# First expert's weights, b2, pads and block tables in the last graph stage, and a norm split in two

**Profiler page.** How to read it: one execution, slowest core, us unless ns; L and a number is a source line. 1 busy time by engine, 2 the same in 40 slices (tenths; PEclk the granted TensorE clock), 3 DMA queues, 4 the chain that set the end, 5 groups by cost and what they waited for, 6 DMA issues and landing times. The chain is left out here.

```text
span 1177.4 us, 24685 instructions
## 1 busy us (share of the span) xinstructions
PE 1032.2 (88%) x8618; PEld 990.9 (84%) x8619; DVE 687.3 (58%) x1798; ACT 527.6 (45%) x1259; POOL 307.0 (26%) x342
## 2 busy tenths in 40 slices
PE   1635999999999999999999989972899999999997
PEld 1325899998989999899999989961899999999997
DVE  6987566656566665756666553123455555555554
ACT  4631344353433435344342523212466666665664
POOL 6130000202011020211202021021356565546633
PEclk9857899999999999999999999555899999999999
DMA  7431000101011010101101010005736672745712
GB/s 250 120 125 44 1 20 9 46 1 45 4 42 37 10 45 1 45 8 38 42 5 45 1 36 18 11 22 171 197 74 154 179 195 36 185 102 123 184 33 36
DMA packets 66316, 80.75 MB, mean 69 GB/s; under 512 B 9334, under 2 KB 57824, under 8 KB 66108
## 3 DMA queue, kind: packets, MB, share of 16 engines
q1 hardware_dynamic: 40924, 48.87, 13.8%
q0 software_dynamic: 25312, 30.80, 12.0%
HBM read 58.16 MB, written 22.37 MB: 68 GB/s over the span
## 5 line engine op out<-in xcount | busy, mean ns | idle before, releaser
L210 PE MATMUL bank<-hTh,w_ihh 128*128 128x250 f32 (+1 forms) x624 | 193.9, 311 | 4.4 <-DVE hTl L1549 4.3
L674 POOL DMA_INDIRECT rows_d<-rows,posu x50 | 64.4, 1288 | 458.7 <-DVE posu L1527 367.1
L212 PE MATMUL bank<-hTh,w_ihl 128*128 128x250 f32 (+1 forms) x624 | 180.8, 290 | 0.0
L211 PE MATMUL bank<-hTl,w_ihh 128*128 128x250 f32 (+1 forms) x624 | 180.6, 289 | 0.0
L2022 DVE TENSOR_TENSOR gTl<-bank,gTh 128x256 fp32r<-128x256 f32 x224 | 94.8, 423 | 139.5 <-ACT gTh L1884 133.4
L722 ACT ACTIVATE counts<-bank 128x450 f16<-128x450 f32 x175 | 95.7, 548 | 133.7 <-PE bank L882 127.7
L882 PE MATMUL bank<-oh_k,oh_a 125*128 125x225 f16 x1050 | 139.0, 270 | 16.8 <-DVE oh_k L1235 16.8
L892 PE MATMUL bank<-counts,xn 128*128 128x250 f16 (+1 forms) x1300 | 149.8, 268 | 2.3 <-issue 2.3
L1235 DVE TENSOR_TENSOR oh_k<-iota_row,k_tab 125x1356 f16<-125x1356 f16 x175 | 149.9, 856 | 0.0
L1878 ACT ACTIVATE bank<-bank,colsT 128x256 f32<-128x256 f32 x224 | 100.1, 447 | 102.0 <-PE bank L212 81.1
L210 PE MATMUL bank<-xTh,w1h 128*128 128x256 f32 x448 | 129.6, 289 | 10.9 <-POOLq L1793 4.5
(11 more groups left out here) (245 smaller groups left out, 2244.8 us busy)
## 6 DMA issues: line engine op xcount, KB each, us to landing
raw_e<-in_L_ffn_W SPq DMA_DIRECT2D x32, 512.0 KB, 6.5
x_blk<-rows_d SPq DMA_DIRECT2D x29, 260.0 KB
w1h<-in_L_ffn_W POOLq DMA_DIRECT2D x7, 1024.0 KB, 9.3
w2h<-in_L_ffn_W POOLq DMA_DIRECT2D x7, 1024.0 KB, 11.8
raw<-in_L_gnn_W_ih SPq DMA_DIRECT2D x6, 512.0 KB, 3.7
xn_row<-xn_d SPq DMA_DIRECT2D x12, 250.0 KB
x_row<-in_x SPq DMA_DIRECT2D x12, 250.0 KB
out<-x SPq DMA_DIRECT2D x12, 250.0 KB
```

Source lines behind the costliest of these rows:

```text
L210: nc.tensor.matmul(out, lh, rh, start=start, stop=False)
L211: nc.tensor.matmul(out, lh, rl, start=False, stop=False)
L212: return nc.tensor.matmul(out, ll, rh, start=False, stop=stop)
L674: pool.indirect_dma_start(out=rows_d, out_offset=bass.IndirectOffsetOnAxis(ap=posu[:, u, c:c + 1], axis=0), in_=rows[:, u, :], in_offset=N ...
```

**Timings so far.**

| what | value |
|---|---|
| median of 3 runs | 1179.6 us (1178.98 to 1179.61) |
| the profiled execution | 1178.95 us, span 1177.4 us |
| mean granted TensorE clock | 0.937 of 2.4 GHz |
| PE busy | 1032.2 us (88%) |
| VectorE (DVE) busy | 687.3 us (58%) |
| ScalarE (ACT) busy | 527.6 us (45%) |
| GpSimd (POOL) busy | 307.0 us (26%) |

**Computes.**

```python
xn = _layernorm(x)
agg = segment_sum(xn[src], dst)                      # [3125, 256]
h = relu(agg @ W_rel + b_rel + xn @ W_root)          # [3125, 512]
i, f, g, o = split(h @ W_ih.T + b_ih + b_hh, 4)      # f is not used
out = (sigmoid(o) * tanh(sigmoid(i) * tanh(g))) @ W_fc + b_fc
x = x + out + mix(xn)                                # mix: per head, xn @ (k.T v / N) + xn

t = _layernorm(x)                                    # first norm
probs = softmax(t @ Wr + br); top_p, top_idx = top_k(probs, 2)
weights = top_p / top_p.sum(-1)
tn = (t - mean(t)) * rsqrt(var(t) + 1e-5)            # second norm
xe = tn[None] * ln_g[:, None] + ln_b[:, None]        # 8 experts, FF = 1024
y = gelu(xe @ W1 + b1) @ W2 + b2
x = x + sum over the two experts of weights * y
```

**Patch.** The first expert's raw weights, their high and low parts, b2, the pad, the tables and their helpers get a place of their own (class First) that is shared with tensors of the graph part which the last aggregation is the last to read (xn16, counts, the one-hot rings and tables moved to the front of the memory for it). Behind the last aggregation SyncE loads the raw weights and b2; in the last stage ScalarE makes a quarter of the high parts ahead of each of the four groups of gates, and VectorE the low part of that quarter ahead of each cell. GpSimd makes the pad and the constants behind the last full stage's rows, ahead of the last rows' norms. VectorE makes the tables behind the last placement, SyncE stores the first expert's pad at the end of the graph block, and ScalarE loads its Gelu table there. The expert part begins with the first block of rows. Apart from that, in each stage the second norm (part 1 of normalise) is moved from ahead of the low parts of agg to behind the low parts of h.

```diff
+class First:
+
+
+    def __init__(self, m_, tag):
+        self.raw = m_.sbuf(tag + "raw_e0", [P, 4, RAW], F32)
+        self.w1 = [m_.sbuf(f"{tag}w1{q}0", [P, KC, FF], F32R) for q in "hl"]
+        self.w2 = [m_.sbuf(f"{tag}w2{q}0", [P, MC, DIM], F32R) for q in "hl"]
+        self.b2_b = m_.sbuf(tag + "b2_b", [P, EXPERTS * DIM], F32)
...
+def load_expert(eng, W1, W2, raw, e, signal):
+    for j in range(4):
+        if j < 2:
+            of = W1[bass.ds(e, 1), j * P:(j + 1) * P, :].rearrange("e p n -> p (e n)")
+            to = raw[:, j, :]
+        else:
+            r = (j - 2) * 4 * P
+            of = W2[bass.ds(e, 1), r:r + 4 * P, :].rearrange("e (m p) n -> p (e m) n", p=P)
+            to = raw[:, j, :].rearrange("p (m n) -> p m n", m=4)
+        eng.dma_start(to, of).then_inc(signal, 16)
+
+
+def fill_end(eng, first, rows_d, e, stored):
+    end = eng.value_load(first.tabi[0:1, K_END + e:K_END + e + 1], min_val=e * CAP,
+                         max_val=e * CAP + NODES)
+    eng.dma_start(rows_d[bass.ds(end, SLOTS), :].rearrange("(h p) f -> p h f", p=P),
+                  first.pad[:, :, :]).then_inc(stored, 16)
...
+        with ExitStack() as first:
+            fe = keep.first = First(Memory(nc, first), "e0_")
         m = Memory(nc, ctx)
+        xn16 = m.sbuf("xn16", [P, 2, SRC_BLOCKS, DIM], F16)
+        counts = m.sbuf("counts", [P, 2, SRC_BLOCKS, PADDED], F16)
+        a_tab = m.sbuf("a_tab", [PART, WINDOWS * PARTS, 2], F16)
+        k_tab = m.sbuf("k_tab", [PART, WINDOWS * PARTS, 2], F16)
+        oh_a = m.sbuf("oh_a", [PART, RING, SLICES, P], F16)
+        oh_k = m.sbuf("oh_k", [PART, RING, SLICES, KEYS + 1], F16)
...
                     load_rows(s.g + 1, 1 - s.parity, s.build_tiles)
+                else:
+
+                    sp.wait_ge(agg_ready, GROUPS)
+                    load_expert(sp, W1, W2, fe.raw, 0, keep.ld_raw_e[0])
+                    sp.dma_start(fe.b2_b[:, :], b2.rearrange("e n -> (e n)").unsqueeze(
+                        0).broadcast_to([P, EXPERTS * DIM])).then_inc(keep.ld_b2, 16)
...
+            sp.wait_ge(keep.tab_ready, 1)
+            sp.wait_ge(keep.moe_const, 1)
+            fill_end(sp, fe, rows_d, 0, keep.st_pad0)
...
+            pool.wait_ge(agg_ready, GROUPS)
+            last = Steps(pool, last_step)
+            g_.iota(fe.ecap[:, :], pattern=[[CAP, EXPERTS]], base=0, channel_multiplier=0,
+                    allow_small_or_imprecise_dtypes=True)
+            g_.iota(fe.steps[:, :], pattern=[[SLOTS, MORE]], base=SLOTS, channel_multiplier=0,
+                    allow_small_or_imprecise_dtypes=True)
+            g_.iota(fe.numbers[:, :], pattern=[[1, LIST]], base=0, channel_multiplier=0,
+                    allow_small_or_imprecise_dtypes=True)
+            last.did(g_.memset(fe.pad[:, :, :], 0.0))
+            last.settle()
+            g_.iota(fe.pad[:, :, DIM:DIM + 1], pattern=[[P, SUB], [0, 1]], base=NODES,
+                    channel_multiplier=1,
+                    allow_small_or_imprecise_dtypes=True).then_inc(keep.moe_const, 1)
             route(None, GROUPS - 1, 0, TILES - FULL_GROUPS * TPG)
...
                 def gates(j):
+                    if not s.build_tiles:
+
+                        act.wait_ge(agg_ready, GROUPS)
+                        act.wait_ge(keep.ld_raw_e[0], 64)
+                        a_.activation(fe.weights(j)[0], fe.raw[:, j, :], ACT.Copy).then_inc(
+                            keep.w_hi0, 1)
                     for q, f in enumerate((ACT.Sigmoid, ACT.Tanh, ACT.Sigmoid)):
...
             weights(GROUPS - 1, end.tiles)
+            a_.activation(fe.spare[:, :], ident[0:1, 0:1], ACT.Gelu)
...
-            def normalise(r, parity, tiles, st):
+            def normalise(r, parity, tiles, st, part):
...
-                moments(lambda u: x2[:, parity, u, :], 0)
-                for u in range(tiles):
-                    ins = v_.tensor_scalar(t_row[:, u, :], x2[:, parity, u, :], mv2[:, u, 0:1],
-                                           rs2[:, 1, u:u + 1], ALU.subtract, ALU.mult)
-                ins.then_inc(t_ready, 1)
+                if part == 0:
+                    moments(lambda u: x2[:, parity, u, :], 0)
+                    for u in range(tiles):
+                        ins = v_.tensor_scalar(t_row[:, u, :], x2[:, parity, u, :],
+                                               mv2[:, u, 0:1], rs2[:, 1, u:u + 1],
+                                               ALU.subtract, ALU.mult)
+                    ins.then_inc(t_ready, 1)
+                    return
                 dve.wait_ge(t_ready, r + 1)
                 moments(lambda u: t_row[:, u, :], 1)
...
                 if s.routes:
-                    normalise(r, 1 - s.parity, TPG, st)
+                    normalise(r, 1 - s.parity, TPG, st, 0)
                 late(s, 0)
                 dve.wait_ge(agg_hi, s.g + 1)
                 for k in range(KC):
@@ -1548,10 +1638,17 @@
                     dve.wait_ge(h_hi, s.g * HC + i + 1)
                     v_.tensor_tensor(hT[1][:, i, 0:n], h32[:, i % 2, 0:n], hT[0][:, i, 0:n],
                                      ALU.subtract).then_inc(h_lo, 1)
+                if s.routes:
+                    normalise(r, 1 - s.parity, TPG, st, 1)
 
                 def cell_out(j):
                     if j < HC - 1:
                         late(s, j + 1)
+                    if not s.build_tiles:
+                        dve.wait_ge(keep.w_hi0, j + 1)
+                        hi, lo = fe.weights(j)
+                        v_.tensor_tensor(lo, fe.raw[:, j, :], hi, ALU.subtract).then_inc(
+                            keep.w_lo, 1)
                     ui, ug, uo = (Use(s, f"{q}{j}") for q in "igo")
...
-            normalise(GROUPS - 1, 0, end.tiles, st)
+            normalise(GROUPS - 1, 0, end.tiles, st, 0)
+            normalise(GROUPS - 1, 0, end.tiles, st, 1)
             choose(end, GROUPS - 1, end.tiles, st)
             place(end, GROUPS - 1, end.tiles, st)
 
+            dve.wait_ge(keep.moe_const, 1)
+            me = Steps(dve, tab_step)
+            E, tabf = EXPERTS, fe.tabf
+            blk, base_, end_ = (tabf[:, a:a + n] for a, n in (
+                (K_BLK, E), (K_BASE, E + 1), (K_END, E)))
+            exp = tabf[:, K_EXP:K_EXP + LIST]
+            me.did(v_.tensor_copy(end_, carry[0:1, :]))
...
+            v_.tensor_copy(fe.tabi[:, :], tabf[:, :]).then_inc(keep.tab_ready, 1)
...
-            load_raw(0, 0)
-            sp.wait_ge(tab_ready, 1)
-            sp.wait_ge(moe_const, 1)
-
-            def fill(e, stored):
-                end = look(sp, K_END + e, e * CAP, e * CAP + NODES)
-                sp.dma_start(rows_d[bass.ds(end, SLOTS), :].rearrange("(h p) f -> p h f", p=P),
-                             pad[:, :, :]).then_inc(stored, 16)
-
-            fill(0, st_pad0)
             sp.wait_ge(st_pad0, 16)
...
-                fill(e, st_pad)
-            sp.dma_start(b2_b[:, :], b2.rearrange("e n -> (e n)").unsqueeze(0).broadcast_to(
-                [P, EXPERTS * DIM])).then_inc(ld_b2, 16)
+                fill_end(sp, fe, rows_d, e, st_pad)
...
-            act.wait_ge(ld_raw_e[0], 64)
-            for j in range(4):
-                if j == 2:
-                    act.wait_ge(tab_ready, 1)
-                    take_x(0)
-                    split_x(0)
-                a_.activation(first_weights(j)[0], raw[:, 0, j, :], ACT.Copy).then_inc(w_hi0, 1)
+            act.wait_ge(tab_ready, 1)
+            take_x(0)
+            split_x(0)
...
             take_meta(0)
-            dve.wait_ge(ld_raw_e[0], 64)
-            for j in range(4):
-                if j == 2:
-                    split_x(0)
-                dve.wait_ge(w_hi0, j + 1)
-                hi, lo = first_weights(j)
-                v_.tensor_tensor(lo, raw[:, 0, j, :], hi, ALU.subtract).then_inc(w_lo, 1)
+            split_x(0)
             dve.wait_ge(ld_b2, 16)
+            dve.wait_ge(e_col_ready, 1)
```

More of the change, by code:

```diff
@@ L189, in program @@
                       for i in range(8)]
+        keep.tab_ready, keep.moe_const, keep.st_pad0, keep.ld_b2, keep.w_hi0, keep.w_lo = (
+            sem(n) for n in ("moe_tab", "moe_const", "st_pad0", "ld_b2", "w_hi0", "w_lo"))
+        keep.ld_raw_e = [sem(f"ld_raw_e{p}") for p in range(2)]
         gnn_phase(nc, sem, keep, xn_d, sums_d, rows_d, out, x, src, dst, W_rel, b_rel, W_root,
                   W_ih, b_ih, b_hh, W_fc, b_fc, kln_w, kln_b, vln_w, vln_b, Wr, br, ln_g, ln_b,
-                  b1)
+                  b1, W1, W2, b2)
         moe_phase(nc, sem, keep, rows_d, spare_d, W1, W2, b2, out)
@@ L203, in sbuf, with weights @@
         return self.stack.enter_context(self.nc.sbuf_tensor(name, shape, dt))
+SUB = SLOTS // P
+LIST = MAXBLK + NODES // SLOTS + 2
+K_BLK, K_BASE, K_END, K_EXP = 0, EXPERTS, 2 * EXPERTS + 1, 3 * EXPERTS + 1
+MORE = NODES // SLOTS
+class First:
[4 more added lines that the diff above has]
+        self.b2_b = m_.sbuf(tag + "b2_b", [P, EXPERTS * DIM], F32)
```

(141 more changed lines are left out.)

**Predicted.** TensorE was taken to bound the graph stages, and a chain of small steps the way to the experts; 13.5 + 1.6 + 14.7 + 13.8 = 43.6 us won gave 1136 us, range 1126 to 1154.

**Outcome.** Change in run time: -3.4%.

| | before | after |
|---|---|---|
| median | 1179.61 us (4 runs, 1178.98 to 1181.73) | 1138.38 us (4 runs, 1135.61 to 1145.87) |
| ratio | | 0.9657, 95% interval 0.961 to 0.9705 |
| span of the profiled execution | 1177.4 us | 1137.0 us |
| mean granted clock of TensorE there | 0.937 | 0.957 |

The change makes the kernel 41.2 us faster (1179.61 - 1138.38); the two profiled spans differ by 40.4 us.

A forecast was written before the change was run, and what follows sets the result against it.

The forecast's parts named there:

- Waits on the low parts of agg: Graph stages: with the second norm moved, nearly all of TensorE's 13.8 us wait over 12 stages is won, 13.5 us.
- a dip of the clock: Behind the 3.1 us wait: TensorE's 3 us at 0.50 clock does not recur, giving back 1.6 us.
- The cell products' slack: Each stage: about 3.3 us of VectorE's norm work fits behind the low parts of h, where cell products have slack.
- The clock in the last stage: Last stage: without the waits no clock fall, so about 39.5 us becomes about 25, counted as 14.7 us won.
- The step to the experts: Between graph part and experts: earlier loads, tables and pads shorten a chain of small steps, 13.8 us won in sum.
- the earlier first block: Start of the expert part: first rows of x_blk issued after about 0.6 us instead of 8.9, 8.2 us won.
- the wait on b2: Ahead of the expert part's second layer: the 4.5 us wait that hangs on b2 goes.
- a second stretch at half clock: Expert part, 829 to 833.8 us: the stretch at 0.50 goes with the wait before the second layer, 2.3 us won.
- GpSimd's constants: Ahead of the last rs: GpSimd's pad work now stands in front of it, 1.2 us lost.
- The slower ending: Full stages: cell products 2.8 us later hold TensorE's banks, 31 us lost against 27 won, 1183 us; slower had chance 0.04.

**Why the prediction was right on the total, and where its terms were off.**

It forecast 1136 us (range 1126 to 1154) and 1138.4 us came, but by a sum whose misses partly cancelled: the waits were worth 3.9 us more than forecast, one step of the way to the experts 1.8 less, and losses of 5.0 and 1.2 us were not in it. That the total came so near is in part luck.

**Main cause.** The larger part of the gain is the second norm, moved behind the low parts of h, alone worth 34.6 us (1181.2 to 1146.6 us when nothing else was changed). TensorE had waited for the low parts of agg in twelve stages, 13.8 us in all, because VectorE did both norms first. Without the second norm ahead of them they are ready before TensorE needs them, and all twelve waits are gone. With the waits goes what they did to the clock: before the change it fell to 1.2 GHz behind the last of them (0.50 from 741.7 us on), and the last stage, from its first matmul on agg to the places of the rows, took 41.3 us, nearly all of it at half rate; after the change the clock stays at 2.4 GHz for the first 19.6 us of that stretch, which takes 26.7 us. That this is the wait's doing is shown by putting the norm back in the last stage alone: one wait of 3.8 us returned, the clock fell inside it, that stretch took 42.0 us and the kernel 1157.8 us, 19.5 us more than with the whole change.

**Waits on the low parts of agg: right in mechanism, sized too small.** The forecast was 13.5 us plus 1.6 for a dip of the clock. Up to the first matmul on agg in the last stage, 11.5 us were won in ten full stages, 4.8 in the stage with the dip and 2.7 in the last: 19.0 us. The step that failed was to take the wait's recorded length as its price. A full stage had recorded about 0.8 us of wait and got 1.13 us shorter (51.10 to 49.97 us; 1.08 on average with the norm moved alone). The recorded 0.80 us began only at the end of the last matmul ahead of the pause: that one and the first behind it started 1.08 us apart, where 0.11 is the distance without the wait, and the next followed 0.21 us later and not 0.12.

**The cell products' slack: held.** The forecast was that the norm's 3.3 us of VectorE's time would hide between the low parts of h and the cells. No wait of TensorE on the gates or the cell came up in the full stages.

**The clock in the last stage: the size came out, the reason only in part.** 14.7 us were forecast (the last stage from 39.5 us to about 25, which is 14.5), 14.6 measured. The forecast said that without the wait the clock would not fall. That step failed: it did fall, 19.6 us after the first matmul on agg, with a matmul started every 0.11 us and a single pause of 0.46 us, 11 us ahead of the fall; with the norm moved alone it fell after 19.0 us, with no pause over 0.11 us. The 7.1 us at half rate that follow cost about 3.6 us (an estimate: half of them). On the other hand, the forecast let ScalarE and VectorE with the new weight work pace the stretch to 25 us, where half of 39.5, all of it at full clock, is 19.8; they held TensorE up by 0.5 us in one recorded wait, and the stretch took 1.4 us more than with the norm moved alone (25.3 us). So the two misses cancelled, and that the size came out is luck. What lets the clock fall there, or keeps it low, is open: behind the 3.1 us wait of the stage before, whose matmuls have 250 columns and not 126, it was back after 3.4 us, but no run took the last stage's small matmuls away.

An earlier fall would also fit the uneven times of the changed kernel: its 1145.87 us run had a mean clock of 0.950 over its span of 1144.2 us, the profiled one 0.957 over 1137.0, which is 2 x (0.050 x 1144.2 - 0.043 x 1137.0) = 17 us more at half clock; up to half of that is lost, 8 us, and the two lie 7.3 us apart. No profile shows where that run's clock fell.

Of the two levels, the Trainium skill ("TensorE: Matmul & The Clock Gate", Part 1: The HAM clock gate) says that the engine is throttled by default and that activity lifts it, and names two states, an idle one at 1.2 GHz and a busy one at 2.4. The traces here agree on the two levels (0.50 and 1.00). That the low level belongs to an idle engine they don't bear out: in this last stage it was granted to one that was busy throughout (0.50 in 743 to 748 us, PE busy 5.00 of 5 us).

**The step to the experts: the direct terms right, the give-back missed.** Forecast: 8.2 us for the earlier first block, 4.5 for the wait on b2, 2.3 for a second stretch at half clock, 1.2 lost to GpSimd's constants. Measured: 8.5 us from the last places to the load of the first block, 4.9 from there to layer 2, 0.5 up to the second block's transposes, 1.0 lost. The 2.3 us came to 0.5 because the second block of rows now arrived after it was wanted (a wait of 1.5 us). Then, from the second block on, 5.0 us were lost that no term foresaw. The 1.2 us in the prologue aren't shown to come from the change: the graph stages begin at 115.1 us before it and at 116.3 after it, but at 116.6 with the norm moved alone, which leaves the prologue as it was. With the norm back in its old place in every stage, the rest of the change won only 8.9 us, against 13.8 in the sum.

**Where the 5.0 us went.** About 3 us are the place of tensors in memory. Splitting the first expert's buffers from the others moved the block of rows, x and g by an odd multiple of 32 bytes; for every even expert the matmuls then started 0.120 us apart and not 0.1175, and a block took 11.95 us and not 11.72. With 32 unused bytes ahead of the rows the block took 11.70 us and the expert part was 3.6 us shorter (361.0 to 357.4 us). Some 2 us more are waits for blocks of rows: 5.1 us in the expert part after the change against 1.8 before, of which 1.5 are the one named above. The shift left them there, and their cause wasn't tried. The odd experts gained from the shift too: about 11.75 us a block became 11.67, and in the last expert 11.52, both less than the 11.7 us of the kernel before. Why the last one gained more isn't known.

**The slower ending**, in which late cell products would hold the gate banks in each full stage (1183 us), didn't happen: each full stage got shorter.

**What to carry to other kernels.**

Look for short waits of the busiest engine that recur in each stage, and ask of the work ahead of them whether anything needs it there: a norm that nobody read until later cost 1.1 us in a stage of 51. A pause just ahead of a stretch of small matmuls can cost many times its length, because the clock may not come back in that stretch (3.8 us of wait cost 19.5). When buffers are split or moved, compare the spacing of untouched matmuls with that of before, since it shows a cost of place that no wait shows.

**What the runs showed of the hardware that was not expected.**

- The granted clock fell in the middle of work: in the last stage, most of whose matmuls have 126 columns, at 742.4 us, 19.6 us after the first matmul on agg, and it stayed at 0.50 to the stage's end. The matmuls started 0.11 us apart before it and 0.21 us behind it, and the only pause of that stretch, 0.46 us, lay 11 us ahead of the fall. With the norm moved alone the clock fell after 19.0 us with no pause over 0.11 us.
- A recorded wait of about 0.8 us in a stream of matmuls was worth 1.08 us when it went (full stages of 51.11 us on average became 50.03 with the norm moved alone).
- Moving operands by 32 bytes changed the spacing of the matmuls of the even experts from 0.120 to 0.1175 us (2%), with the same shapes and the same clock. The weights of these experts lie at 32 modulo 64 bytes in both cases, x and g at 32 in the slow one and at 0 in the fast one; the odd experts' weights lie at 0, and with x and g at 32 theirs ran at about 11.75 us a block, with x and g at 0 at 11.67 (11.52 in the last expert). Which of the pairs is slow was seen in these cases only.
